# A transformer block with two attentions: rotary step with signed sines and one sum, fewer waits of the variance, other orders of work

## What was changed

The rotary step gets a third table plane, the sines negated (one ScalarE operation after the load), so that both halves are one sum: the second operand is read with its halves in reversed order. `rot_done` counts one signal in place of two. The constants that the variance needs share one semaphore; the variance of an element now also waits until the normalised rows of the element before are done. The lists of all engines, `HIGHS`, `LOWS` and `BANKS` are new; the rest of the arithmetic is the same.

```diff
-                cosv = rope_t[:, 0:1, 0:width].to_broadcast([P, 2, width])
-                sinv = rope_t[:, 1:2, 0:width].to_broadcast([P, 2, width])
-                v.tensor_tensor(out, src, cosv, ALU.mult)
-                v.tensor_tensor(src, src, sinv, ALU.mult).then_inc(sin_signal, 1)
+                v.tensor_tensor(out, src, rope_t[:, 0:1, 0:width].to_broadcast([P, 2, width]), ALU.mult)
+                v.tensor_tensor(src, src, rope_t[:, 1:3, 0:width], ALU.mult).then_inc(sin_signal, 1)
                 dve.wait_ge(*sin_value)
-                v.tensor_tensor(out[:, 0, :], out[:, 0, :], src[:, 1, :], ALU.subtract).then_inc(rot_signal, 1)
-                v.tensor_tensor(out[:, 1, :], out[:, 1, :], src[:, 0, :], ALU.add).then_inc(rot_signal, 1)
+                v.tensor_tensor(out, out, src[:, ::-1, :], ALU.add).then_inc(rot_signal, 1)
...
+            def negate_sine():
+                act.wait_ge(ld_rope, 16)
+                s_.activation(rope_t[:, 2, :], rope_t[:, 1, :], ACT.Copy, scale=-1.0).then_inc(sine_negated, 1)
...
                 if bt > 0:
                     dve.wait_ge(*nmr_done[s].at(bt - 1))
+                    dve.wait_ge(*xn_done[s].at(bt - 1))
                 v.memset(fence[s][:], 0.0)
...
                 if bt == 0:
-                    dve.wait_ge(half_ready, 3)
+                    dve.wait_ge(half_ready, 4)
...
 HIGHS = {
-    "act": (("k", 0), ("ck", 0), ("sa", 0), ("w2", 2), ("w2", 0), ("w2", 1),),
-    "dve": (("q", 0), ("v", 0), ("cv", 0), ("cq", 0), ("ca", 0), ("w1", 3), ("w1", 0), ("w1", 2), ("w2", 3),
-             ("w1", 1),),
+    "act": (("q", 0), ("cv", 0), ("ck", 0), ("v", 0), ("sa", 0), ("cq", 0), ("w1", 3), ("w2", 2), ("w2", 3),
+             ("w1", 1), ("w1", 0), ("ca", 0),),
+    "dve": (("k", 0), ("w1", 2), ("w2", 0), ("w2", 1),),
 }
 LOWS = {
-    "dve": (("q", 0), ("v", 0), ("cv", 0), ("w1", 3), ("w1", 2), ("w2", 3), ("w2", 1),),
-    "pool": (("k", 0), ("ck", 0), ("sa", 0), ("cq", 0), ("ca", 0), ("w1", 0), ("w2", 2), ("w2", 0), ("w1", 1),),
+    "dve": (("q", 0),),
+    "pool": (("k", 0), ("ck", 0), ("cv", 0), ("v", 0), ("sa", 0), ("cq", 0), ("w1", 3), ("w2", 2), ("w1", 0),
+             ("w2", 0), ("ca", 0), ("w1", 2), ("w1", 1), ("w2", 3), ("w2", 1),),
 }
...
 # GpSimd's list
-            identity(); ones_source(); value_columns(); identity_rounded(); zero_context_keys(0); power(0, "A")
-            weight_low("k", 0); weight_low("ck", 0); context_low(); power(1, "A"); rotated_low(0, "k")
+            identity(); zero_queries("A1"); power(0, "A"); ones_source(); value_columns(); weight_low("k", 0)
+            context_low(); rotated_low(0, "q"); weight_low("ck", 0); weight_low("cv", 0); rotated_low(0, "k")
...
 # ScalarE
-            zero_queries("A1"); zero_queries("B"); zero_keys(1); zero_keys(0); normalise(0, "A")
-            norm_product_copy(0); weight_high("k", 0); modulate(0, "A"); split_high(0, "A"); weight_high("ck", 0)
-            rotated_high(0, "k"); values_self(0); rotated_high(0, "q"); modulate(1, "A"); split_high(1, "A")
+            zero_keys(0); zero_queries("B"); normalise(0, "A"); norm_product_copy(0); weight_high("q", 0)
+            modulate(0, "A"); negate_sine(); context_high(); weight_high("cv", 0); weight_high("ck", 0)
+            zero_context_keys(0); weight_high("v", 0); rotated_high(0, "k"); normalise(1, "A"); context_keys_high()
...
 # VectorE
-            zero_queries("A0"); statistics(0, "A"); variance(0, "A"); gain_offset(); zero_context_keys(1)
-            weight_high("q", 0); weight_low("q", 0); gamma_beta(0); weight_high("v", 0); split_low(0, "A")
-            weight_low("v", 0); context_high(); statistics(1, "A"); rotate(0, "k"); variance(1, "A")
-            rotate(0, "q"); normalise(1, "A"); rotated_low(0, "q"); weight_high("cv", 0); weight_low("cv", 0)
-            rotate_context_keys(); context_keys_high()
+            zero_queries("A0"); statistics(0, "A"); variance(0, "A"); gain_offset(); zero_keys(1); gamma_beta(0)
+            weight_low("q", 0); split_high(0, "A"); split_low(0, "A"); weight_high("k", 0); rotate(0, "q")
+            rotated_high(0, "q"); rotate(0, "k"); statistics(1, "A"); variance(1, "A"); rotate_context_keys()
...
 # TensorE
-            norm_product(0); norm_transpose(0, "A"); norm_product_turn(0); keep_warm(0, 13); project(0, "k")
-            keep_warm(1, 5); project(0, "q"); project_values(0); project_context_keys(0); project_context_keys(1)
-            norm_transpose(1, "A"); keep_warm(2, 5)
+            norm_product(0); norm_transpose(0, "A"); norm_product_turn(0); keep_warm(0, 12); project(0, "q")
+            project(0, "k"); keep_warm(1, 16); project_context_keys(0); project_context_keys(1)
+            project_context_values(0); project_context_values(1); keep_warm(2, 14); scores_self(0, 0)
...
-            scores_self(0, 3); scores_self(0, 4); keep_warm(3, 7); norm_product(1); scores_self(0, 5)
-            scores_self(0, 6); scores_self(0, 7); norm_product_turn(1); keep_warm(4, 18); max_transpose(0, "A")
...
+            project(1, "q"); norm_product(1); project_context_values(3); max_transpose(0, "A"); project(1, "k")
+            keep_warm(3, 6); shifted_self(0, 0); norm_product_turn(1)
...
-            scores_self(2, 7); project(3, "k"); project(3, "q"); max_transpose(2, "A"); scores_cross(0, 0)
-            keep_warm(5, 6); scores_cross(0, 1); shifted_self(2, 0); shifted_self(2, 1); shifted_self(2, 2)
+            project(2, "k"); keep_warm(4, 6); shifted_self(1, 0); shifted_self(1, 1); shifted_self(1, 2)
```

More of the change, by code:

```diff
@@ L151 @@
-    "Gctk0": (6, 0, 0, 0),
-    "Gctk1": (7, 0, 0, 0),
-    "Gctv": (2, 1, 3, 5),
+    "AlnT": (1, 2, 1, 3),
+    "AmT": (1, 7, 1, 4),
+    "AoT": (7, 2, 5, 5),
+    "Aon0": (3, 2, 1, 5),
+    "Aon1": (1, 4, 2, 1),
+    "Aout": (7, 1, 0, 1),
+    "Apv0": (6, 6, 6, 6),
+    "Apv1": (0, 6, 2, 5),
+    "Ascore0": (2, 2, 4, 5),
+    "Ascore1": (1, 1, 7, 1),
+    "Ascore2": (3, 4, 0, 6),
+    "Ascore3": (4, 7, 1, 4),
+    "Ascore4": (5, 6, 4, 3),
+    "Ascore5": (6, 3, 5, 7),
+    "Ascore6": (1, 2, 0, 5),
@@ new lines @@
+    "Ascore7": (3, 5, 1, 0),
+    "Ascore8": (5, 7, 5, 4),
+    "Ascore9": (6, 6, 7, 3),
+    "Ascore10": (2, 2, 0, 6),
+    "Ascore11": (1, 5, 2, 5),
+    "Ascore12": (7, 1, 1, 2),
+    "Ascore13": (3, 7, 4, 0),
+    "Ascore14": (0, 6, 5, 4),
+    "Ascore15": (5, 0, 7, 5),
+    "Ashift0": (3, 0, 7, 1),
+    "Ashift1": (0, 7, 3, 4),
+    "Ashift2": (6, 5, 1, 2),
+    "Ashift3": (2, 4, 6, 3),
+    "Ashift4": (1, 6, 7, 5),
+    "Ashift5": (4, 0, 3, 1),
+    "Ashift6": (7, 1, 5, 7),
+    "Ashift7": (3, 5, 2, 4),
@@ new lines @@
+    "Ashift8": (5, 2, 7, 3),
+    "Ashift9": (0, 4, 3, 0),
+    "Ashift10": (2, 0, 1, 5),
+    "Ashift11": (1, 1, 5, 1),
+    "Ashift12": (4, 5, 3, 3),
+    "Ashift13": (7, 2, 1, 2),
+    "Ashift14": (3, 2, 4, 4),
+    "Ashift15": (5, 4, 7, 7),
+    "BlnT": (7, 0, 7, 2),
+    "BmT": (3, 6, 0, 2),
+    "BoT": (2, 7, 5, 7),
+    "Bon0": (7, 7, 7, 2),
+    "Bon1": (6, 0, 0, 0),
+    "Bout": (3, 1, 7, 6),
+    "Bpv0": (3, 6, 0, 7),
+    "Bpv1": (3, 4, 6, 6),
+    "Bscore0": (0, 7, 3, 6),
+    "Bscore1": (4, 4, 6, 3),
@@ new lines @@
+    "Bscore2": (0, 0, 4, 7),
+    "Bscore3": (2, 5, 1, 0),
+    "Bscore4": (4, 6, 0, 2),
+    "Bscore5": (7, 4, 3, 5),
+    "Bscore6": (0, 1, 6, 6),
+    "Bscore7": (5, 0, 5, 3),
+    "Bshift0": (1, 0, 2, 7),
+    "Bshift1": (6, 2, 6, 2),
+    "Bshift2": (1, 6, 5, 0),
+    "Bshift3": (7, 3, 0, 5),
+    "Bshift4": (4, 4, 2, 6),
+    "Bshift5": (1, 7, 6, 4),
+    "Bshift6": (7, 0, 7, 2),
+    "Bshift7": (6, 2, 5, 0),
+    "ClnT": (3, 2, 5, 7),
+    "F0": (2, 0, 4, 2),
+    "F1": (5, 5, 2, 0),
+    "F2": (4, 6, 0, 3),
@@ L164 @@
[L164 to L169, removed]
+    "Gwarm2": (3,),
+    "Gwarm3": (1,),
+    "Gwarm4": (0,),
+    "Pc": (6, 0, 1, 7),
+    "Pk": (4, 7, 6, 4),
+    "Pq": (3, 4, 5, 5),
+    "Pv": (7, 4, 0, 2),
 }
@@ L377, in layer_kernel @@
         bank_ends += [(f"F{k}", gelu_done, 2 * k + 2) for k in range(NF // 2)]
-        bank_ends += [(f"Gwarm{k}", kept_warm, k + 1) for k in range(6)]
+        bank_ends += [(f"Gwarm{k}", kept_warm, k + 1) for k in range(5)]
         bank_uses = [(name, BANKS[name], ends, k) for name, ends, k in bank_ends]
@@ L840, in _ @@
-            max_copy(1, "A"); output_high(0, "A")
-            for k in range(4):
+            outputs(0, "A", 0); exps(0, "A", 14); exps(0, "A", 15); load_norm_weight(2); load_bias()
+            load_weight("w1"); modulate(2, "A"); norm_product_copy(2); outputs(0, "A", 1); split_high(2, "A")
+            load_weight("w2"); max_copy(1, "A"); normalise(3, "A"); values_self(1); exps(1, "A", 0)
+            rotated_high(2, "k")
+            for k in range(1, 5):
                 exps(1, "A", k)
-            rotated_high(2, "k")
@@ L860, in _ @@
[L860 to L869 removed]
+            outputs(1, "A", 0); normalise(0, "B"); exps(1, "A", 13); modulate(0, "B"); exps(1, "A", 14)
@@ new lines, in _ @@
```

(64 more changed lines are left out.)

437 lines of the change are left out of this document (145 added, 292 removed).

## The program it belongs to

```python
def _rope(t):                      # per head, head size 16, half = 8
    t1, t2 = t[..., :half], t[..., half:]
    return jnp.concatenate([t1 * cos - t2 * sin, t2 * cos + t1 * sin], axis=-1)

# x (32, 256, 256), context (32, 77, 256), 16 heads, D_FF = 1024
xn = _adaln(x, emb, ln1_w, ln1_b)                 # (x-mu)*rsqrt(var+eps)*(1+gamma)+beta
q, k, v = jnp.split(xn @ qkv_w.T, 3, axis=-1)
x = x + _attn(_rope(q), _rope(k), v) @ sa_out_w.T             # stage A
xn = _adaln(x, emb, ln2_w, ln2_b)
x = x + _attn(_rope(xn @ q_w.T), _rope(context @ k_w.T), context @ v_w.T) @ ca_out_w.T   # stage B
xn = _adaln(x, emb, ln3_w, ln3_b)
x = x + (gelu(xn @ ffn_w1.T + ffn_b1) @ ffn_w2.T + ffn_b2)    # stage C
```

## Baseline

| | |
|---|---|
| time, median of 3 (lowest, highest) | 233.64 us (231.99, 234.44) |
| profiled execution: its time, span of its slowest core | 231.22 us, 229.4 us |
| spans of the 8 cores | 223.0 to 229.4 us |
| mean granted TensorE clock of the cores | 0.933 to 0.962 of full |
| busy: TensorE, VectorE, ScalarE, GpSimd | 204.8 (89%), 166.3 (73%), 127.7 (56%), 65.0 us (28%) |
| filler and other matmuls of the identity, L1258 | 108 records, 13.7 us |
| residue of a weight on GpSimd, L611, and on VectorE, L904 | 1329 ns x9, 842 ns x7 |
| cast of a weight on VectorE, L911 | 551 ns x10 |
| its first such cast, which waits for the load of the query weight | starts at 9.45 us |

### Profiler output for the unedited kernel

The page is one execution under the profiler, slowest core; times in us unless marked ns, Lnnn a source line. Parts: engine busy times, 40 slices in busy tenths (PEclk is TensorE's granted clock), DMA queues, the critical chain, the costliest instruction groups (busy, mean ns, idle before and its releaser), DMA issues.

```text
span 229.4 us, 5126 instructions; the slowest of 8 cores (223.0 to 229.4 us)
## 1 busy us (share of the span) xinstructions
PE 204.8 (89%) x1865; PEld 167.0 (73%) x1865; DVE 166.3 (73%) x388; ACT 127.7 (56%) x235; POOL 65.0 (28%) x83
## 2 busy tenths in 40 slices
PE   7499788949698889889999999999998899999995
PEld 3298686736367647776776777589976898799995
DVE  7279769989588939986599969969675644555553
ACT  8933503025845792356669598975586047856340
POOL 6145406032433430422012212315360135404000
PEclk9799979985979999996899999999999679999999
DMA  4942797637700450426000130040004100010101
GB/s 104 307 145 68 205 253 240 185 99 191 294 4 9 124 156 4 137 73 193 24 4 9 46 99 1 14 137 3 6 7 124 62 3 6 3 47 0 47 2 46
DMA packets 16404, 19.97 MB, mean 87 GB/s; under 512 B 1916, under 2 KB 14428, under 8 KB 16092
## 3 DMA queue, kind: packets, MB, share of 16 engines
q1 hardware_dynamic: 14684, 15.06, 22.3%
q10 hardware_dynamic: 1696, 4.59, 6.7%
HBM read 7.57 MB, written 1.05 MB: 38 GB/s over the span
## 4 chain that ended last, share of the span: by engine, by line
PE 56%; DVE 13%; DMA 9%; ACT 8%; SPq 7%; issue 4%; POOL 1%; ACTq 1%; DVEq 0%
PE bank L1234 22%; PE bank L1461 9%; PE bank L1411 8%; SPq L454 7%; DMA stage<-in_w 4%; PE bank L1362 4%; DVE mx_A L1019 4%; PE bank L1258 3%; PE bank L1344 2%; PE bank L1375 2%; PE bank L1430 2%; PE bank L1288 2%; PE bank L1388 2%; ACT k_st_A L690 2%; DVE bank L977 1%
## 5 line engine op out<-in xcount | busy, mean ns | idle before, releaser
L782 ACT ACTIVATE probs<-bank 128x512 f32<-128x512 f32 (+1 forms) x96 | 50.2, 601 | 15.8 <-PE bank L1375 9.3
L1019 DVE TENSOR_REDUCE mx_A<-bank 128x2 f32<-128x512 f32 x64 | 39.4, 679 | 5.1 <-PE bank L1344 5.1
L810 ACT ACTIVATE h_f<-bank,small_t 128x256 f32<-128x256 f32 x32 | 13.4, 470 | 25.0 <-PE bank L1234 21.7
L1344 PE MATMUL bank<-k_st_A,q_st_A 64*128 64x256 f32 x128 | 14.9, 339 | 7.6 <-DMA q_st_A<-rot_h_q 2.1
L611 POOL TENSOR_TENSOR w_lo<-stage,w_hi 128x512 fp32r<-128x512 f32 x9 | 12.0, 1329 | 34.0 <-ACT w_hi L709 18.0
L1411 PE MATMUL bank<-probs,v_a 128*32 128x256 f32 x256 | 20.0, 437 | 1.1 <-ACT probs L782 0.7
L1234 PE MATMUL bank<-t_hi_C,w_hi 128*128 128x256 f32 x64 | 19.8, 309 | 0.0
L1344 PEld LDWEIGHTS bank<-k_st_A,q_st_A 64*128 64x128 f32 x128 | 10.4, 208 | 12.4 <-issue 3.9
L1234 PE MATMUL bank<-t_lo_C,w_hi 128*128 128x256 f32 x64 | 18.8, 294 | 0.0
L1461 PE MATMUL bank<-w_hi,h_hi 128*128 128x256 f32 x64 | 18.8, 294 | 0.0
L1234 PE MATMUL bank<-t_hi_C,w_lo 128*128 128x256 f32 x64 | 18.7, 293 | 0.0
(11 more groups left out here) (183 smaller groups left out, 534.8 us busy)
## 6 DMA issues: line engine op xcount, KB each, us to landing
k_st_A<-rot_h_k SPq DMA_DIRECT2D x16, 128.0 KB, 2.3
q_st_A<-rot_h_q SPq DMA_DIRECT2D x16, 128.0 KB, 2.3
stage<-in_w ACTq DMA_DIRECT2D x2, 1024.0 KB, 10.3
q_st_B<-rot_h_c SPq DMA_DIRECT2D x16, 128.0 KB, 2.3
k_st_A<-rot_c_k SPq DMA_DIRECT2D x8, 128.0 KB, 2.2
q_st_A<-rot_c_q SPq DMA_DIRECT2D x8, 128.0 KB, 2.3
lnw_s<-in_lnw ACTq DMA_DIRECT2D x2, 512.0 KB, 6.5
q_st_B<-rot_c_c SPq DMA_DIRECT2D x8, 128.0 KB, 2.2
```

The lines of the kernel that those rows point to most:

```text
L782: s_.activation(probs[0:rows, PROBS[f"{s}{k}"][bt], :], bank(f"{s}shift{k}", bt)[0:rows, :], ACT.Exp, scale=SCALE).then_inc(p_done[s].sem, 1)
L810: s_.activation(h_f[:, ring(bt, k), j, :], bank(f"F{k}", bt)[:, j * L:(j + 1) * L], ACT.Gelu, bias=b1_t[:, 2 * k + j:2 * k + j + 1]).then_ ...
L1019: v.reduce_max(mx["A"][:, t, par, pair:pair + 2], bank(f"Ascore{k}", bt).rearrange("p (a n) -> p a n", a=2), AX.X).then_inc(mx_done["A"].s ...
L1344: last = mm(o[par][:, j * L:(j + 1) * L], q_st[f"A{bt % 2}"][r, 2 * c + j, t * P:(t + 1) * P], k_st[bt % 2][r, 2 * c + j, :], start=True, ...
```

## On the chip

Run time went down by 4.3%.

The kernel takes 223.31 us (221.93 to 224.65) where the kernel before, on the same chip, took 232.81 us (231.00 to 234.44). The ratio is 0.957, with a 95% interval of 0.946 to 0.968.

What follows compares the result with a forecast made beforehand. TensorE was taken to bound the kernel only from about 100 us on. Terms of 1 + 1 + 1.5 + 0.5 = 4 us, less a quarter for new waits, gave 3 us: 233.6 becomes 230.6 us, range 225.5 to 235.0.

Steps and rivals of the forecast that it cites:

- Where the gain is made: Whole kernel: the gain lies mostly in the first 100 us; behind them the change reorders the same matmuls.
- The start: Before the first normalise: two of ScalarE's four clears move away, some 3.6 us; capped by the query weight, counted 1 us.
- One sum for two in the rotary step: VectorE's rotary step: sums of 421 and 413 ns become one of 688 ns, perhaps six on the path; 1 us.
- Weight casts and residues off VectorE: VectorE, 20 to 100 us: six of seven residues (5.1 us) and six of ten casts leave; counted 1.5 us.
- Fillers: Between scores and shifted scores: fewer of the 54 filler matmuls, where 36 records fill 4.30 us of chain; some 0.5 us.
- The other side: TensorE waits behind GpSimd's slower residues or has one more low-clock stretch: 3 us lost, 236.5 us; slower by over 1%: 0.16.
- The sum: Whole kernel: 1 + 1 + 1.5 + 0.5 = 4 us, less a quarter for waits the new orders make: 3 us.

## Looking back

### Why the prediction had the direction right and the size wrong

It forecast 3 us less and a range from 225.5 us; measured were 9.5 us less, 223.31 us.

- **Where the gain is made.** The prediction put it into the first 100 us, because TensorE was busy only 66.5 of 80 us there and nearly all the time behind. That was right: by the median over the cores, the changed kernel is 8.5 us ahead at the last maximum of element 2, at 88 us, and 7.6 us ahead at the end.
- **The start, counted at 1 us.** The idea was that clears moved off ScalarE let the first normalise begin earlier, up to the load of the query weight. The mechanism was right, the term somewhat small. With all four clears back on ScalarE the changed kernel's mean span over the cores grew by 3.1 us in the profiled execution and by 1.7 us on the average of two; in the kernel before, moving them brought 1.9 us.
- **One sum for two in the rotary step, counted at 1 us.** The operation became as much shorter as was said (687 ns for 421 + 413), but little of it reaches the end: with the two sums put back the ratio was 0.958 (0.949 to 0.967) against 0.957, and the mean span 0.3 us longer.
- **Weight casts and residues off VectorE, counted at 1.5 us.** Both the price and the idea that there is one price were wrong. Put back into the changed kernel this work cost 5.5 us of mean span (ratio 0.989). Taken off in the kernel before, alone, it brought 0.6%, 1.4 us, close to the term, and left element 2's first maximum where it was, 84.4 against 84.7 us. In the new lists element 1's 16 maxima stand in one piece, the next step waits for the last of them, and 3.7 us of casts and residues between them stand in the chain. In the old lists a wait of 3.1 to 4.2 us for the product of the next norm weights lay under that work: it came to light on VectorE on all 8 cores when the work was taken out.
- **Fillers, counted at 0.5 us.** Fewer small filler matmuls were to stand between element 0's two sets of scores. Not tested by a run. The 36 records that filled 4.30 us of the chain at 41 us are gone from it, but on the slowest core 24 records fill 4.46 us of the chain at 11 us.
- **The other side.** It was priced at 3 us lost and an end at 236.5 us (233.6 and 3 are 236.6): TensorE waiting behind GpSimd, or a clock at half for one stretch more. Neither came: on core 4 of the changed kernel, from 14 to 90 us, TensorE waited for no residue of a weight and only 1.3 us for GpSimd's residues of an input, and the clock went the other way.
- **The sum.** The step that failed is that the terms were priced one by one from rows of the old schedule, added, and then cut by a quarter. The parts do not add. In the old lists the start and the weights together bring 1.2% (ratio 0.988, interval 0.980 to 0.995) of the whole change's 4.3%; taken out of the changed kernel one at a time, they cost 3.1 and 5.5 us of mean span, more together than the 7.3 us that the whole change brought. There was no term for TensorE's waits that the new orders take away, and none for the clock on the gaining side; it was named only as the way to lose. The direction was right because two of the terms are real, but most of the gain stands in no term.

The main cause of the measured outcome: with the new orders of the first 88 us TensorE waits less and is at half clock for a shorter time. On the mean of the cores the time without a matmul fell from 24.9 to 21.2 us, and what was lost to the clock during matmuls from 10.2 to 5.4 us, together 8.5 us, with 1.2 us given back elsewhere; mean span 225.9 to 218.6 us. One of the waits that went is that of TensorE for the load of the second norm weights, 0.2 to 2.0 us on every core at 38 us.

How far the lower loss of clock follows from the shorter waits is not shown by a run of its own. Over the eleven kernels that were run the two go together only roughly: mean idle times of 21, 25, 29, 40 and 44 us (changed kernel, kernel before, and three with rearranged lists) went with losses during matmuls of 5, 10, 13, 12 and 20 us, but three kernels with 24 to 25 us of idle time lost 8, 11 and 10 us, and in the kernel before cores with nearly the same idle time (24 to 26 us) lost between 7 and 14 us. So where the waits stand counts, and not their sum alone. That VectorE is free of weight work is a needed part of the gain (5.5 us when withdrawn), but not enough by itself.

What stays open is how much the order of elements 0 and 1 brings by itself. Four kernels with that order put in or taken out were run, at ratios of 1.067, 1.116, about 1.00 and 1.022 to the kernel before, and each had large waits that belong to its own lists: an input's statistics ahead of its load, DMAs that spread element 1's parts over the stacks and met the loads of w1 and w2 (8.1 us of waiting), a residue that GpSimd made too late, and fillers in a bank that was not free beside a wait for norm weights that was left in. The best estimate, 2.3 us between two milestones of the third, is worked out, not shown. Open too is what the order of the loads brings: the changed kernel loads w1, w2 and the third norm weights behind element 0's exponentials, and no run moves these loads alone. That the later lists bring nothing is seen from the milestones: the lead at 88 us is that of the end.

### What to carry to other kernels

Where lists of several engines are tuned as a whole, don't add up prices of single edits: an edit that frees an engine is worth what the next waiting step makes of it, which was 0.6% in one schedule and 3.2% in the other here. Before taking it off, look what else the next step waits for: here a second wait of 3 to 4 us lay under the first. Work that nobody needs soon (weights for a later stage, 2 MB of their loads) should stand behind the chain's present step on every engine and queue, not only on the busy one. And give TensorE's clock a term of its own, on both sides: count the waits that a change removes or makes ahead of dense work, since the loss to half the clock was of the size of the waits' own change here: 4.8 us beside 3.7 us over the whole kernel, 3.3 beside 4.5 us up to 95 us.

### What the runs showed of the hardware

- Small waits went with more than their length. When weight work was put back on VectorE of the changed kernel, 3.3 us more idle time came with 2.4 us more lost to the clock. In the kernel before the clock fell to half on all 8 cores at 48 to 51 us, for 6.8 to 10.2 us, with no pause of TensorE above 2.5 us in the 12 us ahead.
- In the profiled executions of all eleven kernels, each on 8 cores, the granted share of TensorE's clock is either 1 or one half.
- DMAs of 128 KB that spread parts over a stack took 2.2 to 2.4 us from issue to landing with no load in flight (the last seven of element 1's twelve in the kernel before, on all cores). In the changed kernel, from the third on, they took 3.3 to 5.7 us while loads of 256 KB, and beside the last of them also loads of 512 KB and 1 MB, were on their way. When two loads of 1 MB each ran beside them, the last eight took 9.9 to 14.8 us, and TensorE waited 8.1 us on one core.
- A sum whose second operand is read with its two halves in reversed order takes 687 ns for 512 columns, no more than the product of the same size without that order (689 ns).
